# W1's first two columns of each own half in passes of 384 and of 128 tokens, the filler's pause removed

## The chip, the cores and the metric

The kernel runs on all 8 cores of one Trainium2 chip. Cores 0 to 3 (die 0) take the first sequence, cores 4 to 7 the second. The metric is device time in microseconds of the slowest core. Engines: TensorE (PE; PEld is its weight load), VectorE (DVE), ScalarE (ACT), GpSimd (POOL), SyncE (SP, which only issues DMAs).

## The reference

One layer: a half-weighted feed-forward part, attention, and the feed-forward part again, on (2, 4096, 2048) in float32.

```python
x = x + 0.5 * ffn(layernorm(x))
x = x + attn(layernorm(x))          # 16 heads, latent keys and values of 64, causal
x = x + 0.5 * ffn(layernorm(x))

def ffn(x):
    h = relu(einsum('bsd,de->bse', x, W1) + b1)
    alpha = softmax(einsum('bse,ek->bsk', h, W2) + b2)      # 8 experts
    vx = einsum('krd,bsd->bskr', V, x)                      # rank 64
    uvx = einsum('kdr,bskr->bskd', U, vx)
    return einsum('bsk,bskd->bsd', alpha, uvx)
```

## The kernel before

Each core computes keys and values of its whole sequence (8 blocks of 512 tokens, a = 0 to 7, phase 1), and the outputs of its own 8 tiles of 128 tokens (phase 2). The second feed-forward part of the own tiles is done in two halves of 512 tokens: a = 8 (tiles 0 to 3) and a = 9 (tiles 4 to 7).

All engines walk through one list, `ORDER`, of tokens (stage, a, b, part), and each issues what is its own in that order, with semaphores between engines. So the place of a token in the list is its place in the queue of each engine that it concerns. The stages of the text: `S`, one attention step (576 in all; scores of 128 keys for 4 heads x 128 queries, then ScalarE's exponential); `CV`, four matmuls of 65 columns with the result; `MK` the mask of a diagonal step and `CE` the normalisation of a head group, both on VectorE; `CT` (transposes of a tile's context), `QT` (two, transposes of queries, copied by VectorE), `A` (a small matmul); `WO` the output projection; `F3`, `FR`, `FN`, `XH` the layer norm of an own tile on VectorE and ScalarE; `X3` brings a normalised tile, transposed, into `x3t`, by DMA for tiles 0 to 6 (L1623) and by TensorE and a VectorE copy for tile 7 (L789, L1287). Then `W1` (16 columns of 128, each 16 matmuls in 4 parts, L685; relu into `hb` on VectorE for a = 8, L1183, on ScalarE for a = 9, L1330), `Z`, `V` (L730), `SP` (VectorE, L1043, releases V's bank), `T` (transposes of `sp`, L742, copied by VectorE, L1056) and `U` (L769).

Phase 2's attention is filled up by `spread` (L195): the steps `S` of tiles 3 to 7 (480 of them, `S` 96 to 575) stand in the list, and the filler (`WO`, `own`, `x3`, `W1`, `V`, some `U`) is put between them in proportion to its cost (`COST`, L163; 4 where none is given, which is four matmuls of 512 columns). `GAP` has cost 16 and no work: it makes the list pause between `X3` of tile 3 and the first `W1` part. `CT`, `QT`, `A` have due steps, and are put in at the next step at which the filler is at the first part of something (`first_part`, L171). A normalised tile comes at least 5 steps after its `F3`, its `X3` at least 6 (`AFTER`).

PSUM: while the steps run, `S` has banks w0, w1 and m2, and all filler (with `QT`, `CT`, `A`) has m0 and m1 in turn; a token waits until the one before it on its bank was read (`free_of`, `PRIOR`, `RELEASE`). Behind the last step five banks go round. W1's weights come from `w1_d` into four slots `w1r`: SyncE refills a slot when the column that used it is done, for the column four further on (L1495, issued from the `W1` token).

Behind the last step the list goes on: U of a = 8, `WO` 7, tile 7's norm, the rest of U, `X3` 7, and the whole of a = 9.

## Time and profile before

| | us |
|---|---|
| three runs, median | 1382.29 |
| lowest, highest | 1379.41, 1387.47 |
| profiled execution, its own time | 1393.84 |
| its span on the slowest core (core 0) | 1392.3 |
| spans of cores 1 to 7 | 1386.6, 1379.1, 1370.0, 1384.3, 1374.4, 1382.4, 1372.9 |
| VectorE busy, share of the span | 588.4, 42% |
| ScalarE busy, share of the span | 534.6, 38% |

Attention of tiles 3 to 7 ends, on core 0, near 1283 us; the second own half's W1 begins at 1303.48. The table by stretch has the length, each engine's busy time with its instruction count in brackets, the granted TensorE clock as a share of full speed, the share of the DMA engines and GB/s. In order of time, a line is start, duration, engine, line, operation, output and inputs, shapes and count; in brackets at its end the idle time of the engine before it and what ended it. A busy TensorE matmul has a modelled end, some 0.16 us behind the start of the next; differences of starts are what the text works with. Some matmul records are missing: a group of four may show as x3 with a later start.

### The profile page before, as it was taken

What the parts mean: (1) busy time and instruction counts of PE and PEld (TensorE: products, weight loads), DVE (VectorE), ACT (ScalarE), POOL (GpSimd) and SP (SyncE); (2) the same over time, 40 slices, a digit from 0 to 9 for tenths busy, and PEclk for the clock granted to TensorE, in tenths of its full rate; (3) what the DMA queues carried; (4) which work ended last, traced back from release to release, by engine and by line L of the source; (5) the groups of instructions that cost most, each with busy time, mean ns of one, the idle gap of its engine ahead of it and who ended that gap; (6) DMA issues with size and microseconds to landing.
All of it is one profiled execution on the core that took longest, in us unless ns stands there. A gap on an engine that the chain in (4) does not pass through costs nothing.

```text
span 1392.3 us, 27798 instructions; the slowest of 8 cores (1370.0 to 1392.3 us)
## 1 busy us (share of the span) xinstructions
PE 1286.4 (92%) x9409; PEld 672.2 (48%) x9579; DVE 588.4 (42%) x1133; ACT 534.6 (38%) x997; POOL 93.0 (7%) x143
## 2 busy tenths in 40 slices
PE   3977999989989999999899999998999999989998
PEld 2434545545545444444354444455555555555444
DVE  5122263553644634645434327655553141125304
ACT  3330222332231222322221200476887788776110
POOL 3000100010110000100000000212011010000000
PEclk9998999999999999999999999999999999999999
DMA  9998763996995995997996715413461112225763
GB/s 217 194 193 139 130 186 102 171 180 165 172 254 115 192 203 128 194 224 148 245 246 157 188 50 150 94 37 118 114 191 62 62 62 66 89 47 174 249 213 121
DMA packets 154118, 210.30 MB, mean 151 GB/s; under 512 B 90112, under 2 KB 98560, under 8 KB 150144
## 3 DMA queue, kind: packets, MB, share of 16 engines
q1 hardware_dynamic: 138720, 167.59, 48.1%
q0 software_dynamic: 15264, 40.93, 18.0%
q8 instruction: 83, 1.36, 0.4%
q14 instruction: 51, 0.42, 0.1%
HBM read 174.44 MB, written 46.14 MB: 158 GB/s over the span
## 4 chain that ended last, share of the span: by engine, by line
PE 68%; DMA 14%; SPq 6%; DVE 5%; issue 4%; ACT 1%; another core or an unknown queue 1%; POOL 0%; DVEq 0%; ACTq 0%; POOLq 0%
PE ps_w L664 19%; PE ps_m L719 6%; PE ps_m L685 6%; PE ps_w L899 6%; PE ps_m L769 6%; DMA xa<-xt 5%; SPq L1523 4%; PE ps_m L957 4%; PE ps_m L857 4%; DMA w1s<-w 3%; PE ps_m L899 3%; DMA x2n_d<-xn 3%; PE ps_x L932 3%; PE ps_kv L932 2%; PE ps_kv L724 2%
## 5 line engine op out<-in xcount | busy, mean ns | idle before, releaser
L664 PE MATMUL ps_w<-xh,w1s 128*128 128x512 bf16 x1987 | 458.7, 381 | 10.0 <-DMA w1s<-w 6.0
L664 PEld LDWEIGHTS ps_w<-xh,w1s 128*128 128x128 bf16 x2048 | 195.1, 98 | 238.6 <-issue 21.0
L1330 ACT ACTIVATE hb<-ps_w,cf_sb 128x512 bf16<-128x512 f32 x135 | 92.2, 683 | 456.2 <-PE ps_w L664 307.2
L769 PE MATMUL ps_m<-uw,sT 128*128 128x512 bf16 x569 | 141.2, 379 | 8.9 <-DVE x1buf L1074 3.6
L899 PE MATMUL ps_w<-w1s,kt_sb 65*128 65x512 bf16 x384 | 142.8, 383 | 5.1 <-DVE w1s L1241 1.1
L719 PE MATMUL ps_m<-vw,xh 128*128 128x512 bf16 x492 | 138.6, 382 | 2.9 <-DVE sp L1043 2.9
L724 PE MATMUL ps_kv<-wkv_sb,xh 128*128 128x128 bf16 x512 | 112.6, 220 | 14.2 <-DMA vw<-varr 13.1
L1074 DVE SCALAR_TENSOR_TENSOR xa<-ps_m,sg,xa 128x512 f32<-128x512 f32 x96 | 71.5, 744 | 103.2 <-PE ps_m L769 89.9
L1387 ACT ACTIVATE vupt_sb<-ps_w 128x512 bf16<-128x512 f32 x179 | 104.4, 600 | 26.9 <-PE ps_kv L932 17.2
L1387 ACT ACTIVATE q2l_sb<-ps_w 128x512 bf16<-128x512 f32 x179 | 104.5, 599 | 24.7 <-PE ps_kv L932 13.3
L685 PE MATMUL ps_m<-xh,w1s 128*128 128x512 bf16 x373 | 92.9, 379 | 2.4 <-ACT vupt_sb L1387 0.9
L719 PEld LDWEIGHTS ps_m<-vw,xh 128*128 128x128 bf16 x512 | 50.4, 98 | 76.5 <-issue 18.7
L769 PEld LDWEIGHTS ps_m<-uw,sT 128*128 128x128 bf16 x588 | 54.2, 98 | 64.6 <-issue 10.0
L899 PE MATMUL ps_m<-w1s,kt_sb 65*128 65x512 bf16 x192 | 73.8, 384 | 1.3 <-ACT q2l_sb L1387 0.4
L980 DVE BATCH_NORM_STATS2 st<-xsb 128x6 f32<-128x512 f32 x108 | 66.7, 678 | 10.4 <-DMA xsb<-xt 10.4
L1079 DVE BATCH_NORM_STATS2 st<-xa 128x6 f32<-128x512 f32 x96 | 66.6, 694 | 9.9
L1321 ACT ACTIVATE xn<-xsb,nb,rr 128x1024 bf16<-128x1024 f32 x54 | 66.6, 1234 | 8.4 <-DMA xh<-xn 4.5
L957 PE MATMUL ps_m<-w1s,xh 128*128 128x512 bf16 x221 | 58.9, 388 | 7.3 <-DMA w1s<-wop_d 3.6
L857 PE MATMUL ps_m<-w1s 128*128 128x512 bf16 x256 | 61.9, 385 | 0.6 <-DVE a L1173 0.5
L1466 POOL TENSOR_TENSOR xh<-cb_sb,qsum 128x512 bf16<-128x512 bf16 x32 | 33.0, 1060 | 436.2 <-DVE t L1223 391.0
L1387 ACT ACTIVATE vupt_sb<-ps_m 128x512 bf16<-128x512 f32 x93 | 55.7, 599 | 16.4 <-PE ps_x L932 8.6
L1387 ACT ACTIVATE q2l_sb<-ps_m 128x512 bf16<-128x512 f32 x93 | 55.8, 600 | 10.4 <-PE ps_m L899 4.9
(169 smaller groups left out, 1416.7 us busy)
## 6 DMA issues: line engine op xcount, KB each, us to landing
xa<-xt SPq DMA_DIRECT2D x128, 256.0 KB, 7.0
xsb<-xt SPq DMA_DIRECT2D x54, 512.0 KB, 9.3
w1s<-w_d SPq DMA_DIRECT2D x32, 512.0 KB, 3.7
x_d<-x1buf SPq DMA_DIRECT2D x12, 1024.0 KB, 6.8
w1s<-w POOLq DMA_DIRECT2D x16, 512.0 KB, 38.7
mix<-wq POOLq DMA_DIRECT2D x32, 256.0 KB, 9.4
mix<-wop POOLq DMA_DIRECT2D x32, 256.0 KB, 10.0
w_d<-w1s SPq DMA_DIRECT2D x16, 512.0 KB, 10.3
```

Of the source, the lines that this page charges most:

```text
L664: mm = t.matmul(pw[:, :], w1s[:, 2048 * b + 128 * k:2048 * b + 128 * k + 128], xh[a % 2][:, 512 * k:512 * k + 512], start=(k == 0), stop=( ...
L685: mm = t.matmul(pw[:, :], w1r[i % 4][:, 128 * k:128 * k + 128], x3t[:, k, :], start=(k == 0), stop=(k == 15))
L719: mm = t.matmul(pv[:, :], lhs, vw[:, 512 * k:512 * k + 512], start=(k == 0), stop=(k == 15))
L724: t.matmul(ps_kv[:, 128 * b:128 * b + 128], lhs, wkv[:, 128 * k:128 * k + 128], start=(b == 0 and k == 0), stop=False, skip_group_check=True)
L769: mm = t.matmul(pu[:, :], sl[:, 128 * c:128 * c + 128], uw[:, 2048 * c + 512 * nn: 2048 * c + 512 * nn + 512], start=(c == 0), stop=(c == 3))
L857: mm = t.matmul(bank_of(key)[:, :].rearrange("p (h l) -> p h l", h=8), x2t[a % 2][:, 128 * k:128 * k + 128], wqv[:, 8 * b:8 * b + 8, k, :] ...
L899: mm = t.matmul(pw[:, :], kt_sb[:, 128 * i:128 * i + 128], qat[j % 2][:, 512 * hg:512 * hg + 512], start=True, stop=not extra)
L932: mm = t.matmul(ps_cv[c % 2][:, 65 * hh:65 * hh + 65], probs_of(n)[:, 128 * hh:128 * hh + 128], vtok[:, 65 * i:65 * i + 65], start=(first ...
L957: mm = t.matmul(bank_of(key)[:, :], cvt[a % 4][:, 128 * c:128 * c + 128], wb[:, 2048 * c + 512 * b: 2048 * c + 512 * b + 512], start=(c == ...
L1074: v.scalar_tensor_tensor(dst, bank_of(key)[:, :], sg[a % 3][:, g:g + 1], xa[i % 4][:, :], ALU.mult, ALU.add).then_inc(S['x1'], 1)
L1330: s.activation(hb[b % 4][:, :], pw[:, :], AF.Relu, bias=b1[:, b:b + 1]).then_inc(S['relu'], 1)
L1387: s.activation(probs_of(a), bank_of(key)[:, :], AF.Exp).then_inc(S['ex'], 1)
```

## The change

The two first columns of each own half leave the stage `W1`. `first_columns(a)` gives tokens `WA` (both columns, four parts each, on tokens 0 to 383) and `WB` (one token a column, 16 matmuls on tokens 384 to 511). `WA` waits for tiles 0 to 2 of the half alone, `WB` for its last tile. In the filler `WA` and `WB` follow `X3` of tile 3, and `GAP` is gone; a `WA` part costs 3, a `WB` 4. For a = 9 `WA` stands before `X3` 7 and `WB` behind it. Each has a PSUM bank and a relu of its own (signals `wa`, `rla`), `Z`'s first group waits for both, and SyncE refills the slots of columns 0 and 1 at `WB`.

```diff
--- before.py
+++ after.py
@@ -136,6 +136,13 @@
     return o
 
 
+def first_columns(a):
+
+
+    return ([('WA', a, m, p) for m in range(2) for p in range(4)],
+            [('WB', a, m, 0) for m in range(2)])
+
+
 def v_parts(a):
     v = [[('V', a, t, p) for p in range(4)] for t in range(4)]
     z = [('Z', a, 3, 0)]
@@ -161,7 +168,7 @@
 
 
 COST = {'QS': 0, 'QL': 0, 'QM': 0, 'XH': 0, 'F3': 0, 'FR': 0, 'FN': 0, 'SP': 0, 'A': 1, 'Z': 2, 'ZT': 1,
-        'T': 1, 'X3': 0, 'GAP': 16, 'CT': 2, 'QT': 2}
+        'T': 1, 'X3': 0, 'WA': 3, 'CT': 2, 'QT': 2}
 LAG = 3
 Q_AFTER = ((('QX', 2), ('QN', 3), ('QR', 5), ('QL', 8), ('QM', 11)),
            (('QX', 1), ('QN', 2), ('QR', 3), ('QL', 5), ('QM', 8)))
@@ -169,7 +176,7 @@
 
 
 def first_part(tok):
-    if tok[0] in ('Q', 'WO', 'W1', 'V'):
+    if tok[0] in ('Q', 'WO', 'W1', 'V', 'WA'):
         return tok[3] == 0
     return tok[0] != 'Z'
 
@@ -243,8 +250,7 @@
                 if d > c:
                     later(d, tok)
                     continue
-            if tok[0] != 'GAP':
-                o.append(tok)
+            o.append(tok)
     o += [tok for _, tok in late]
     late = []
     while due or fill:
@@ -300,7 +306,8 @@
     for j in range(3):
         fill += (wo[j + 1][:2] + own[j] + wo[j + 1][2:6] + x3[j]
                  + wo[j + 1][6:])
-    fill += own[3] + x3[3] + [('GAP', 0, 0, 0)] + w1_parts(8, 0, 8) + wo[4]
+    wa, wb = first_columns(8)
+    fill += own[3] + x3[3] + wa + wb + w1_parts(8, 2, 8) + wo[4]
     fill += w1_parts(8, 8, 9) + own[4] + w1_parts(8, 9, 16) + v_parts(8)
     fill += x3[4] + wo[5] + own[5] + u8[:2] + x3[5]
     fill += wo[6] + own[6] + u8[2:3] + x3[6]
@@ -308,8 +315,9 @@
     for n in range(576, 576 + LAG):
         o += behind(n)
     o += u8[3:6] + [('CT', 7, 0, 0)] + u8[6:9] + wo[7]
-    o += own[7] + u8[9:] + x3[7]
-    o += w1_parts(9, 0, 16) + v_parts(9) + u_parts(9)
+    wa, wb = first_columns(9)
+    o += own[7] + u8[9:] + wa + x3[7] + wb
+    o += w1_parts(9, 2, 16) + v_parts(9) + u_parts(9)
     return o
 
 
@@ -332,6 +340,9 @@
         if st in stages and (st, a, b) not in d:
             d[(st, a, b)] = len(d) + 1
     return d
+
+
+N_WAB = count_of('WA', 'WB')
 
 
 N_B1, N_R1, N_W1, N_Z = (count_of(s) for s in ('B1', 'R1', 'W1', 'Z'))
@@ -381,6 +392,7 @@
            'WM': ('wme', one(count_of('WM'))), 'Q': ('qe', N_Q),
            'QT': ('qte', N_QT), 'A': ('ae', N_A), 'CT': ('cte', N_CT),
            'WO': ('x2', N_WO), 'X3': ('x3e', N_X3), 'W1': ('relu', N_W1),
+           'WA': ('rla', N_WAB), 'WB': ('rla', N_WAB),
            'T': ('st_', N_T),
            'KM0': ('km2', one(count_of('KM0'))),
            'KM1': ('km4', one(count_of('KM1'))),
@@ -413,7 +425,7 @@
             name = 'S'
         elif st == 'W1' and a < 8:
             name = 'W'
-        elif st in M_STAGES or (st in ('W1', 'T') and a >= 8):
+        elif st in M_STAGES or (st in ('W1', 'T', 'WA', 'WB') and a >= 8):
             name = 'M' if i < FIRST_S else 'B' if i < FINAL_S else 'C'
         elif st in ('KT', 'WU', 'T'):
             name = 'X'
@@ -428,7 +440,7 @@
 
 BANK, PRIOR = place_banks()
 
-SIGNALS = ('b1', 'r1', 'lnx', 'st', 'nb1', 'xh', 'w', 'relu', 'z',
+SIGNALS = ('b1', 'r1', 'lnx', 'st', 'nb1', 'xh', 'w', 'wa', 'rla', 'relu', 'z',
            'zte', 'sm', 'ez', 'v', 'sp', 'tp', 'st_', 'u', 'kvf',
            'x1', 'b2', 'fz', 'lnf', 'r2', 'fzv', 'kve', 'kn', 'kt', 'kte',
            'xh2', 'x2p', 'x1st', 'wm', 'wme', 'fold', 'wue',
@@ -667,20 +679,36 @@
                             xh[a % 2][:, 512 * k:512 * k + 512],
                             start=(k == 0), stop=(k == 15))
                     mm.then_inc(S['w'], 1)
+                elif st in ('WA', 'WB'):
+                    pw = bank_of(key)
+                    i = 16 * (a - 8) + b
+                    t0, n = (0, 384) if st == 'WA' else (384, 128)
+                    if p == 0:
+                        t.wait_ge(*free_of(key))
+                        t.wait_ge(R['wrl'][i % 4], 16 * (i // 4 + 1))
+                    ks = range(4 * p, 4 * p + 4) if st == 'WA' else range(16)
+                    for k in ks:
+                        if b == 0 and k % 8 == 0:
+                            tiles = range(3) if st == 'WA' else (3,)
+                            for j in [4 * (a - 8) + c for c in tiles]:
+                                c = N_XN[('XH', 8 + j, k // 8)]
+                                if j == 7:
+                                    t.wait_ge(S['x3e'], 1 + k // 8)
+                                else:
+                                    t.wait_ge(R['xnd'][(c - 1) % 3],
+                                              16 * moved(c))
+                        mm = t.matmul(pw[:, 0:n],
+                                      w1r[i % 4][:, 128 * k:128 * k + 128],
+                                      x3t[:, k, t0:t0 + n],
+                                      start=(k == 0), stop=(k == 15))
+                    if ks[-1] == 15:
+                        mm.then_inc(S['wa'], 1)
                 elif st == 'W1':
                     pw = bank_of(key)
                     i = 16 * (a - 8) + b
                     if p == 0:
                         t.wait_ge(*free_of(key))
                         t.wait_ge(R['wrl'][i % 4], 16 * (i // 4 + 1))
-                    if b == 0 and p in (0, 2):
-                        for j in range(4 * (a - 8), 4 * (a - 8) + 4):
-                            n = N_XN[('XH', 8 + j, p // 2)]
-                            if j == 7:
-                                t.wait_ge(S['x3e'], 1 + p // 2)
-                            else:
-                                t.wait_ge(R['xnd'][(n - 1) % 3],
-                                          16 * moved(n))
                     for k in range(4 * p, 4 * p + 4):
                         mm = t.matmul(pw[:, :],
                                       w1r[i % 4][:, 128 * k:128 * k + 128],
@@ -690,6 +718,8 @@
                         mm.then_inc(S['w'], 1)
                 elif st == 'Z':
                     t.wait_ge(S['relu'], N_W1[('W1', a, 4 * b + 3)])
+                    if a >= NB and b == 0:
+                        t.wait_ge(S['rla'], N_WAB[('WB', a, 1)])
                     if a == 0 and b == 0:
                         t.wait_ge(S['w2l'], 16)
                     if b == 0 and a > 0:
@@ -1177,12 +1207,20 @@
                     v.tensor_reduce(amin[:, :], a_sb[a % 2][:, :], axis=AX.X,
                                     op=ALU.min).then_inc(S['am'], 1)
                 elif st == 'W1' and a == 8 and p == 3:
-                    n = N_W1[key]
-                    v.wait_ge(S['w'], n)
-                    v.wait_ge(S['z'], (n - 1) // 4)
+                    v.wait_ge(S['w'], N_W1[key])
+                    v.wait_ge(S['z'], 4 * a + b // 4)
                     v.tensor_scalar(hb[b % 4][:, :], bank_of(key)[:, :],
                                     b1[:, b:b + 1], 0.0, ALU.add,
                                     ALU.max).then_inc(S['relu'], 1)
+                elif st == 'WB' and a == 8 or (
+                        st == 'WA' and a == 8 and p == 3):
+                    v.wait_ge(S['wa'], N_WAB[key])
+                    v.wait_ge(S['z'], 4 * a)
+                    t0, n = (0, 384) if st == 'WA' else (384, 128)
+                    v.tensor_scalar(hb[b][:, t0:t0 + n],
+                                    bank_of(key)[:, 0:n], b1[:, b:b + 1],
+                                    0.0, ALU.add, ALU.max).then_inc(
+                                        S['rla'], 1)
                 elif st == 'XH' and a >= NB:
                     n = N_XN[key]
                     v.wait_ge(S['fzv'], a + 1)
@@ -1322,13 +1360,20 @@
                                  AF.Identity, bias=nb1[:, g:g + 1],
                                  scale=rr1[:, g:g + 1]).then_inc(S['xh2'], 1)
                 elif st == 'W1' and (a < NB or (a == 9 and p == 3)):
-                    n = N_W1[key]
-                    s.wait_ge(S['w'], n)
-                    if n > 4:
-                        s.wait_ge(S['z'], (n - 1) // 4)
+                    s.wait_ge(S['w'], N_W1[key])
+                    if a > 0 or b > 3:
+                        s.wait_ge(S['z'], 4 * a + b // 4)
                     pw = bank_of(key)
                     s.activation(hb[b % 4][:, :], pw[:, :], AF.Relu,
                                  bias=b1[:, b:b + 1]).then_inc(S['relu'], 1)
+                elif st == 'WB' and a == 9 or (
+                        st == 'WA' and a == 9 and p == 3):
+                    s.wait_ge(S['wa'], N_WAB[key])
+                    s.wait_ge(S['z'], 4 * a)
+                    t0, n = (0, 384) if st == 'WA' else (384, 128)
+                    s.activation(hb[b][:, t0:t0 + n], bank_of(key)[:, 0:n],
+                                 AF.Relu, bias=b1[:, b:b + 1]).then_inc(
+                                     S['rla'], 1)
                 elif st == 'ZT':
                     n = N_ZT[key]
                     s.wait_ge(S['sm'], 6 * (n - 1) + 2)
@@ -1594,9 +1639,12 @@
                         load_w1r(b - 8)
                     elif b < 14:
                         load_x2t(b - 12)
-                elif st == 'W1' and a >= NB and p == 3:
+                elif st == 'WB' or st == 'W1' and a >= NB and p == 3:
                     i = 16 * (a - 8) + b
-                    y.wait_ge(S['w'], N_W1[key])
+                    if st == 'WB':
+                        y.wait_ge(S['wa'], N_WAB[key])
+                    else:
+                        y.wait_ge(S['w'], N_W1[key])
                     if i + 4 < 32:
                         load_w1r(i + 4)
                 elif st == 'Q' and p == 3 and (b == 1 or a == 7):
```

## Rows read from the trace of the kernel before

**Rows 1.** Page, part 1: busy time, share of the span, instructions.

```profile
PE 1286.4 (92%) x9409; PEld 672.2 (48%) x9579; DVE 588.4 (42%) x1133; ACT 534.6 (38%) x997; POOL 93.0 (7%) x143
```

**Rows 2.** TensorE in order of time, core 0, pause: start us, us, engine, line, operation.

```profile
1028.94 1.03 PE L957 MATMUL ps_m<-w1s,xh 128*128 128x512 bf16 x4
1037.02 0.38 PE L899 MATMUL ps_w<-w1s,kt_sb 65*128 65x512 bf16 x1
1037.51 0.38 PE L899 MATMUL ps_w<-w1s,kt_sb 65*128 65x512 bf16 x1
1038.89 0.81 PE L685 MATMUL ps_m<-xh,w1s 128*128 128x512 bf16 x3 [0.88 <-ACT vupt_sb L1387]
```

**Rows 3.** The same, V stage of the first own half and the `WO` behind it.

```profile
1225.16 0.38 PE L742 MATMUL ps_m<-cb_sb,sp 128*128 128x128 bf16 x4
1227.10 0.81 PE L730 MATMUL ps_m<-vw,xh 128*128 128x512 bf16 x3 [1.56 <-DVE sp L1043]
1235.22 0.28 PE L932 MATMUL ps_kv<-vtok,q2l_sb 128*128 128x65 bf16 x4
1235.34 0.39 PE L742 MATMUL ps_m<-cb_sb,sp 128*128 128x128 bf16 x4
1238.02 1.57 PE L957 MATMUL ps_m<-w1s,xh 128*128 128x512 bf16 x4 [1.95 <-DVE sp L1043]
```

**Rows 4.** Table by stretch, core 0: length, busy PE, PEld, DVE, ACT, POOL, clock, DMA.

```profile
1020.47:1029.16 8.69, 8.54 (x88) 4.84 (x87) 4.37 (x7) 7.56 (x16) 0.00 (x0) 1.00 0.44 83
1029.81:1038.89 9.08, 7.36 (x82) 5.13 (x81) 4.09 (x9) 8.40 (x18) 0.00 (x0) 1.00 0.74 240
```

**Rows 5.** TensorE in order of time, first W1 matmuls on cores 1 and 2.

```profile
1032.19 1.02 PE L685 MATMUL ps_m<-xh,w1s 128*128 128x512 bf16 x4 [0.68 <-DMA xh<-xn]
...
1023.76 1.86 PE L685 MATMUL ps_m<-xh,w1s 128*128 128x512 bf16 x4 [0.56 <-DMA xh<-xn]
```

**Rows 6.** VectorE at tile 3's normalisation; landing of its transposed loads (L1623).

```profile
1034.33 1.53 DVE L1190 TENSOR_SCALAR xn<-w1s,r,nb 128x1024 bf16<-128x1024 f32 x2 [0.18 <-DVE nb L1143]
...
DMA to landing us min/median/max: 3.1/3.2/3.3
```

**Rows 7.** TensorE in order of time, core 0, head of the second own half.

```profile
1301.66 1.06 PE L789 MATMUL ps_m<-cb_sb,xn 128*128 128x128 bf16 x16
1303.48 3.61 PE L685 MATMUL ps_w<-xh,w1s 128*128 128x512 bf16 x15 [0.76 <-DVE xh L1287]
```

**Rows 8.** Line 789 alone: engine, operation, count, ns least/median/most, first and last start.

```profile
L789 PEld LDWEIGHTS ps_m<-cb_sb,xn x144: 95/98/152, 18.2 to 1302.4; 128*128 128x128 bf16 x144
L789 PE MATMUL ps_m<-cb_sb,xn x144: 216/219/314, 18.2 to 1302.5; 128*128 128x128 bf16 x144
```

**Rows 9.** TensorE in order of time, V stage: core 4 (V 3), core 5 (WO 5).

```profile
1217.42 1.71 PE L730 MATMUL ps_m<-vw,xh 128*128 128x512 bf16 x4 [1.34 <-DVE sp L1043]
...
1220.68 1.02 PE L957 MATMUL ps_m<-w1s,xh 128*128 128x512 bf16 x4 [1.96 <-DVE sp L1043]
```

**Rows 10.** VectorE in order of time, core 0, V stage.

```profile
1225.72 0.42 DVE L1056 COPY sT<-ps_m 128x512 bf16<-128x512 bf16 x1 [9.36 <-PE ps_m L742]
1226.06 0.68 DVE L1043 TENSOR_TENSOR sp<-ps_m,al 128x512 bf16<-128x512 f32 x1
1236.24 0.41 DVE L1265 TENSOR_TENSOR xa<-xa,cb_sb 128x512 bf16<-128x512 bf16 x1
1237.20 0.68 DVE L1043 TENSOR_TENSOR sp<-ps_m,al 128x512 bf16<-128x512 f32 x1
```

**Rows 11.** Who waited for whom, TensorE, 960 to 1283: us, times, longest.

```profile
PE ps_m L957 <- DVE xh L1272: 0.5, 1, 0.5
```

**Rows 12.** Table by stretch, columns as in rows 4, behind the wait of `WO` 5.

```profile
1237.00:1242.00 5.00, 3.98 (x24) 2.03 (x26) 0.87 (x2) 1.73 (x4) 0.00 (x0) 0.66 0.87 224
```

**Rows 13.** VectorE, copies of tile 7's transposes.

```profile
1302.66 1.27 DVE L1287 COPY xh<-ps_m 128x1024 bf16<-128x1024 bf16 x2
```

**Rows 14.** W1 column refills (L1495) of the second own half, to landing.

```profile
DMA to landing us min/median/max: 3.3/4.0/5.5
```

## The prediction

> **What bounds the kernel now.** I read the page first. TensorE is busy for most of the span [rows 1]; no other engine comes near, so a microsecond counts where TensorE stands idle in front of work that it could do, or where it runs slower than it can. The change touches two places: the head of W1 for the first own half, inside attention, and the head of W1 for the second own half, behind attention. So next I read the table by stretch and the order of time on TensorE at both.
>
> The first place is the pause. From the end of the last `WO` part (start 1028.94 us, four matmuls) to the first W1 matmul TensorE runs only `S` and `CV` [rows 2]. The reader should see two things there: the `S` steps follow each other in 0.49 us (1037.02, 1037.51), and there is a wait of its own in front of W1. A step costs TensorE 0.216 us for the `S` matmul of 512 columns (four such take 1.03, one 0.38: 0.65/3) and 0.12 us for its four `CV` matmuls (1235.22 to 1235.34 in [rows 3]), 0.338 us in all. The other 0.15 us of each step is ScalarE, whose exponentials fill 8.40 of the 9.08 us [rows 4]. In the dense stretch before it TensorE has 8.54 of 8.69 us [rows 4]: there TensorE is the bound, and filler put between steps makes no step wait.
>
> The wait in front of W1 is on the transposed load of tile 3. On core 1 the releaser is named, 0.68 us, DMA `xh<-xn` [rows 5]; core 0 names ScalarE [rows 2] and shows x3 instead of x4, so one matmul record is missing and W1 really began 0.22 us earlier, at 1038.67. VectorE starts to normalise tile 3 at 1034.33, and a transpose lands 3.1 to 3.3 us behind its issue [rows 6].
>
> **The change, part by part.** The planner spreads the filler of tiles 3 to 7 by cost: a part with s units ahead of it comes out at step c = 3 + 477 s / T, rounded up, which is `S` 96 + c. T is 583 before. The pause (16) goes, and the two columns cost 8 x 3 + 2 x 4 = 32, what they cost before, so T becomes 567. All positions below are worked out in that way.
>
> *The pause.* W1's first part goes from s = 144 (c = 121, `S` 217) to s = 128 (c = 111, `S` 207). The stretch between WO's end, 1028.94 + 4 x 0.216 = 1029.80, and 1038.67 is 8.87 us. It holds 16 steps (`S` 202 to 217) with 64 `CV` matmuls, 16 x 0.338 = 5.41 us of work. TensorE is thus idle for 3.46 us. After the change these steps have filler between them, as in the dense stretch, which leaves some 0.1 us of its own. **Gain 3.4 us.**
>
> What could be late next: the 384-token pass needs tile 2. Its normalisation begins at `S` 192 and the pass at `S` 207, 15 steps of about 0.6 us (0.34 and 477 steps for 567 units of 0.216 us) or 9 us. Tile 3 took 1038.67 - 1034.33 = 4.34 us from the same point, so 4.7 us are left over. The 128-token pass comes at s = 152, c = 131, `S` 227; tile 3 is now normalised at `S` 212, again 15 steps and 9 us. Both waits are covered. SyncE waits for `WB` before it refills w1r slots 0 and 1, but column 4 is four columns of spread filler away.
>
> *The short passes.* 16 transposes, each with weights of its own and 128 moving columns, take 1.06 us [rows 7]: less one duration of 0.22 [rows 8] that is (1.06 - 0.22)/15 = 0.056 us apiece. On a straight line between that and 0.216 us for 512 columns, 384 columns take 0.163 us. A pair makes 0.219 us instead of 0.216; over 64 pairs **0.2 us are lost**. No row shows such passes under W1 weights. Below nothing the cost can't be, since the streamed columns are the same. Above, if none of the weight load (98 ns, [rows 8]) were hidden behind 128 columns, 64 x (0.098 - 0.056) = 2.7 us; I take the low end, as the transposes load weights for each matmul too. The Trainium skill, TensorE: Matmul & The Clock Gate, section Back-to-back issue gap, has about 81 ns per matmul of 128 columns in a stream of weight load and matmul. By it the loss would be an estimated 1.8 us; this trace's transposes don't agree.
>
> *Banks.* The filler has two banks in turn; two tokens more keep the turn for what follows. `QT` 5 now falls between `WA` 1 and `WB` 0 at `S` 226, one step ahead of `WB` 0, which takes the bank of its first half. That copy is on VectorE and takes some 0.7 us; behind it TensorE has the second `QT` half and one step. No row shows this; the bounds are none and the 0.76 us of [rows 7], where TensorE waits for the same kind of copy. I take **0.2 us lost**. VectorE gets two more short relu instructions; it is idle most of this stretch.
>
> *Later filler is moved against the steps.* Three waits of TensorE on VectorE depend on what stands between. (1) `T` 0 of the V stage and `V` 3: before, both at c = 404, with nothing in between (1225.16 to 1227.10, [rows 3]). Core 4 shows the same wait at 1.34 us with four records [rows 9], core 0 lacks one. After: `T` at s = 473, c = 401, `V` 3 at 402, so a step of **0.34 us** fills it. (2) `T` 1 and `WO` 5: before at c = 417 and 418, `S` 514. In that step VectorE has the mask and the normalisation of a head group (1236.24 to 1237.20, [rows 10]) in front of `SP` 3, which releases the bank. `T` 1 began at 1235.34, `WO` 5 at 1238.02: 2.68 us. After they are at 416 and 417, ahead of both. Then it is as with `T` 0, where `SP` starts 0.90 us behind `T` (1226.06) and `V` 3 truly starts at 1226.88, 1.72 us behind. **Gain 0.96 us.** (3) `CT` 3, `A` 5, `WO`: before at c = 73, 74, 75, after at 71, 75, 78 with a `WO` part directly behind `CT` on the other bank; the wait listed as 0.5 us [rows 11], with a record missing, goes. **Gain 0.3 us.** Others may come in the same way; I put 1 us either side into the range.
>
> *The clock.* Behind the wait (2) the granted clock is 0.66 in 1237 to 1242 us [rows 12]: of 5 us some 3.4 at the lower level (1.2 GHz), and the four matmuls at 1238.02 take 1.57 us instead of 1.03. That loses 1.7 us. Core 2 also has the low level behind the pause (1.86 us for four, [rows 5]), core 4 behind wait (1) (1.71), while core 5 has it not even behind 1.96 us [rows 9]. With (2) down to about 1 us idle, shorter than wait (1) is today, I expect that core 0 keeps the full clock: **gain 1.7 us**; the bounds are 0 and 3.4 (a core with two).
>
> *The second own half.* Before: transposes of tile 7 from 1301.66, copies from 1302.66 (VectorE was behind with U's sums), W1 at 1303.48 [rows 7, 13]; idle 1.82 - 0.90 = 0.92 us. The two passes now stand in front of the transposes, but these still stand directly in front of the 128-token pass, and so does the copy. I work it out: VectorE is free, the copy can start 0.56 + 0.22 = 0.78 us behind the first transpose (with four transposes it was 0.56, 1225.16 to 1225.72 in [rows 3, 10], and there are eight), takes 0.68, and the matmul follows 0.14 later: 1.60 - 0.90 = 0.70 us idle. `WB`'s eight matmuls on the first half last only 0.45 us, while the second copy is 0.59 behind the first: 0.14 more. So 0.84 against 0.92, **nothing**. W1's slots are refilled two columns later: column 4 is wanted 0.9 + 6.9 = 7.8 us behind the refill's issue, and these land in 5.5 us at most [rows 14].
>
> Sum: -3.4 - 0.34 - 0.96 - 0.3 - 1.7 + 0.2 + 0.2 = -6.3 us. The profiled execution took 1393.84 us (span 1392.3, and 1.5 around it), 0.8% above the median 1382.29 of three runs (1379.41 to 1387.47), and would become 1387.5; from the median 1376.0.
>
> **Rivals.** *Only the pause is won.* The clock still falls once, or `WO` 5 waits as long as before: -3.4 - 0.3 + 0.4 = -3.3 us, 1379.0. For it: the low level comes behind waits of 1.34 us on one core and not on others, so the link is loose.
> *Weight loads show.* If the short passes can't hide their loads, 2.5 us more than in my sum: 1378.5. Against it: the transposes of [rows 7].
> *The pause moves and isn't won.* If ScalarE were the real bound of the attention steps, the idle time would only be spread: about 1382. Against it: 0.60 us per step of TensorE, 0.49 of ScalarE.
> *Slower: the late refill.* In the second half slot 0 is refilled behind `WB` 0. From a landing of 7.8 us on, W1's column 4 waits; to undo the gain takes 14 us, and 25 us would give 1376 + 17 = 1393. Against it: 5.5 us at most.
> *More is won.* If the slowest core loses the low clock twice, 1374.
>
> **How the numbers follow.** Forecast 0.47; only the pause 0.25; weight loads 0.06; nothing won 0.11; slower 0.05; more 0.06. A measurement of this kernel tells about 0.5% (6.9 us) from no change. The forecast, -0.46%, stands just inside; noise puts two fifths of it outside, with the better case and a little of the next: faster 0.30, same 0.65, slower 0.05. The range reaches from the better case with noise, 1371.5, to short of no gain, 1381.0.
>
> **What would show it.** Right: no stretch of bare `S` and `CV` between the last `WO` 3 part and the 384-column matmuls; no wait on DMA there or at `WB` 0; `WA` at 0.163 and `WB` at 0.056 us per matmul; `WO` 5 idle by about 1 us, and a granted clock of 1.00 behind it; a wait near 0.7 us on VectorE's copy, now between transposes and `WB` 9. Wrong: `WB` 0 waiting on DMA, steps 0.49 us apart with filler between, a new wait at `QT` 5 over 0.5 us, W1 9 column 4 waiting on its load.

## The result, and the profile after

| | before | after |
|---|---|---|
| median, us (20 runs each, same chip) | 1382.16 (1376.23 to 1478.32) | 1379.34 (1370.24 to 1586.93) |
| profiled execution, us; its span | 1393.84; 1392.3 | 1378.93; 1377.3 |
| spans of the eight cores, us | | 1357.6 to 1377.3 |

The ratio is 0.9957, with a 95% interval of 0.9937 to 0.9976: 5.9 us faster, at least 3.3 and at most 8.7. The medians alone differ by 2.8 us; they are taken over all runs, disturbed ones among them, which the ratio leaves out. 5.9 us is 0.43%, inside the band of 0.5% that I had called "same".

The first part of the page after, to be read against [rows 1]:

```profile
span 1377.3 us, 27951 instructions; the slowest of 8 cores (1357.6 to 1377.3 us)
PE 1281.2 (93%) x9476; PEld 673.7 (49%) x9643; DVE 592.6 (43%) x1135; ACT 535.0 (39%) x999; POOL 94.0 (7%) x143
```

One share of TensorE's time has gone from 92 to 93%. More can't be read there: the slowest core of the two executions lies 15 us apart, while the cores of one execution differ by 20 us among themselves through what happens ahead of attention. So I read the rest by stretches between two instructions that both kernels have.

The bare stretch is gone. On TensorE, core 1, in order of time (start, us, engine, line, operation), the first columns now stand among the steps:

```profile
1000.41 1.03 PE L987 MATMUL ps_m<-w1s,xh 128*128 128x512 bf16 x4
...
1002.42 0.81 PE L700 MATMUL ps_m<-xh,w1s 128*128 128x384 bf16 x4
...
1004.09 0.81 PE L700 MATMUL ps_m<-xh,w1s 128*128 128x384 bf16 x4
...
1016.32 1.05 PE L700 MATMUL ps_m<-xh,w1s 128*128 128x128 bf16 x16 [0.25 <-issue]
...
1018.84 1.05 PE L700 MATMUL ps_m<-xh,w1s 128*128 128x128 bf16 x16
```

The last `WO` part of tile 3 (1000.41) is followed by the first part of `WA` 2.0 us after its start, with no wait on a DMA. Before, 9.7 us lay between the same two starts (1028.94 to 1038.67 on core 0), and a wait for tile 3's transposed load ended them [rows 2, 5]. Four matmuls of 384 columns take 0.81 us, thus 0.81 less one duration of about 0.33 over three: 0.16 apiece. Sixteen of 128 columns with a weight load each take 1.05: (1.05 - 0.22)/15 = 0.055 apiece, as the transposes of [rows 7].

The V stage of core 1, which answers to [rows 3, 9]:

```profile
1195.77 1.02 PE L760 MATMUL ps_m<-vw,xh 128*128 128x512 bf16 x4 [0.98 <-DVE sp L1073]
...
1206.44 1.02 PE L987 MATMUL ps_m<-w1s,xh 128*128 128x512 bf16 x4 [0.89 <-DVE sp L1073]
```

`V` 3 waits 0.98 us where it waited 1.34, `WO` 5 waits 0.89 where it waited 1.95. On VectorE of the same core, the counterpart of [rows 10]:

```profile
1205.27 0.42 DVE L1086 COPY sT<-ps_m 128x512 bf16<-128x512 bf16 x1 [9.65 <-PE ps_m L772]
1205.61 0.68 DVE L1073 TENSOR_TENSOR sp<-ps_m,al 128x512 bf16<-128x512 f32 x1
1206.21 0.42 DVE L1303 TENSOR_TENSOR xa<-xa,cb_sb 128x512 bf16<-128x512 bf16 x1
```

The mask (L1303) now stands behind the gated product (L1073) that frees the bank; before, mask and normalisation stood between the copy and that product. Behind the wait the clock stays up. The table by stretch for core 0, whose `WO` 5 starts at 1219.12, has the columns of [rows 12]:

```profile
1218.00:1223.00 5.00, 4.11 (x44) 2.33 (x43) 2.73 (x7) 3.08 (x7) 0.00 (x0) 1.00 0.90 275
```

1.00 in place of 0.66.

But there is a new wait, of a `CV` on a mask. From the list of who waited for whom (us, times, longest), core 1:

```profile
PE ps_kv L962 <- DVE xa L1303: 1.3, 1, 1.3
PE ps_m L760 <- DVE sp L1073: 1.0, 1, 1.0
PE ps_m L987 <- DVE sp L1073: 0.9, 1, 0.9
PE ps_w L700 <- DVE xh L1325: 0.5, 1, 0.5
```

and VectorE and then TensorE of that core in order of time around it:

```profile
1104.91 0.64 DVE L1249 TENSOR_TENSOR mix<-xsb 128x1024 bf16<-128x1024 bf16 x1
1105.65 1.22 DVE L1253 TENSOR_REDUCE nq<-mix 128x16 f32<-128x1024 bf16 x1
...
1107.61 2.99 DVE L1228 TENSOR_SCALAR xn<-x1buf,r,nb 128x1024 bf16<-128x1024 f32 x2 [0.18 <-DVE nb L1173]
1110.53 1.25 DVE L1303 TENSOR_TENSOR xa<-xa,cb_sb 128x512 bf16<-128x512 bf16 x1
```

```profile
1110.20 0.38 PE L929 MATMUL ps_w<-w1s,kt_sb 65*128 65x512 bf16 x1
1111.93 0.28 PE L962 MATMUL ps_kv<-vtok,xa 128*128 128x65 bf16 x4 [1.34 <-DVE xa L1303]
```

With the filler earlier, the normalisation of tile 4 (L1228, two instructions, 2.99 us) has slid in right behind the chain that prepares tile 7's queries (L1245 to L1261). Mask 25 (step 364) comes behind both, and `CV` waits for it. It is there on all eight cores.

In the second half (core 1, order of time), against [rows 7]:

```profile
1265.77 1.02 PE L799 MATMUL ps_m<-uw,sT 128*128 128x512 bf16 x4 [1.53 <-DVE sT L1086]
...
1269.22 5.36 PE L700 MATMUL ps_m<-xh,w1s 128*128 128x384 bf16 x32
1274.42 0.61 PE L819 MATMUL ps_w<-cb_sb,xn 128*128 128x128 bf16 x8
1274.87 0.61 PE L819 MATMUL ps_m<-cb_sb,xn 128*128 128x128 bf16 x8
1275.97 1.20 PE L700 MATMUL ps_w<-xh,w1s 128*128 128x128 bf16 x16 [0.50 <-DVE xh L1325]
```

The wait on VectorE's copy stands between the transposes and the 128-token pass, 0.50 in place of 0.76 us. The refills of the W1 columns land at most 5.4 us behind their issue ([rows 14]: 5.5); on core 4:

```profile
DMA to landing us min/median/max: 3.2/4.3/5.4
```

Attention can be taken apart in the same way. Tables of my own, worked out from the instructions in order of time: *attention* here is the time from the normalisation of head group 12 to that of head group 31 on VectorE (L1294, L1256 before), ahead of the pause to the last one. It takes 310.89 us before and 306.91 after, mean of eight cores: 3.98 less. Part of this is the low clock. To see the rest without it, I take one core of before on which the clock never fell (core 5, with [rows 9]) and one of after (core 3), and sum TensorE's idle time by the kind of instruction that it stands in front of:

| idle in front of | `S` | `CV` | `WO` | `V` | `QT` | `W1`, `WA`, `WB` | `A` | `Z` | all | work | length |
|---|---|---|---|---|---|---|---|---|---|---|---|
| before, us | 11.34 | 1.53 | 3.11 | 1.51 | 1.36 | 1.14 | 0.64 | 0.22 | 21.12 | 287.85 | 308.97 |
| after, us | 11.23 | 2.42 | 1.27 | 1.14 | 0.90 | 0.77 | 0.26 | 0 | 18.52 | 288.08 | 306.60 |

Of the 3.98 us, 2.4 are thus idle time (2.6, less 0.2 of dearer work), and the other 1.6 are the clock. One column surprises: `S` waits have not moved, though the pause, whose two head groups held 2.5 us of them, is gone. Three more stretches, from start to start on TensorE, as most cores have them:

| kernel | V 0 of the first half to `WO` 5 | `WO` 5 to last `S` | last `S` to V 0 of the second half |
|---|---|---|---|
| before | 38.92 | 40.28 | 81.63 |
| after | 38.38 | 39.43 | 81.60 |

From `WO` 0 to the end of TensorE's last matmul, mean of all cores, it is 433.23 before and 429.59 after, 3.64 us. That lies inside the interval of the whole kernel's ratio (3.3 to 8.7), so the stages that the change touches can carry it all; whether the other 2 us of the 5.9 are more than scatter stays open, as no stretch shows them.

### The profile page after: what moved, and what is told of

Read it like the earlier page. It is cut to its first block, busy times and chain, and to the rows that moved or that the text cites. A ratio compares the mean times of both kernels' runs of the same rounds, so it can differ in the third digit from the quotient of the medians.

```text
span 1377.3 us, 27951 instructions; the slowest of 8 cores (1357.6 to 1377.3 us)
## 1 busy us (share of the span) xinstructions
PE 1281.2 (93%) x9476; PEld 673.7 (49%) x9643; DVE 592.6 (43%) x1135; ACT 535.0 (39%) x999; POOL 94.0 (7%) x143
## 4 chain that ended last, share of the span: by engine, by line
PE 73%; DMA 12%; SPq 4%; DVE 4%; issue 3%; ACT 1%; another core or an unknown queue 1%; POOL 0%; DVEq 0%; ACTq 0%; POOLq 0%
PE ps_w L676 21%; PE ps_m L749 7%; PE ps_m L799 7%; PE ps_w L929 6%; PE ps_m L713 5%; DMA xa<-xt 4%; PE ps_m L887 4%; PE ps_m L987 4%; DMA w1s<-w 3%; PE ps_m L929 3%; PE ps_x L962 3%; SPq L1568 2%; PE ps_kv L962 2%; PE ps_kv L754 2%; PE ps_w L713 1%
## 5 line engine op out<-in xcount | busy, mean ns | idle before, releaser
L713 PE MATMUL ps_m<-xh,w1s 128*128 128x512 bf16 x332 | 81.9, 379 | 1.2
```

Source lines behind the costliest of these rows:

```text
L713: mm = t.matmul(pw[:, :], w1r[i % 4][:, 128 * k:128 * k + 128], x3t[:, k, :], start=(k == 0), stop=(k == 15))
```

## The experiments

Two theories run through the expectations: that of the prediction, by which each step without filler costs 0.15 us wherever it stands, so that a pause that goes is won; and its rival, by which ScalarE holds attention back in the mean and idle time taken from one place comes back in another. Edits stand against the changed kernel where nothing else is said; where `GAP` comes back, its cost of 16 comes back with it, and lines that only follow from an edit are left out. The ratios are of whole executions against the kernel before. Where the interval holds 1, the ratio tells no change, and what is said rests on the stretches and waits of the profile.

**The second half alone.** The first half as before, with its pause; only tile 7's head is split.

```
-    fill += own[3] + x3[3] + wa + wb + w1_parts(8, 2, 8) + wo[4]
+    fill += own[3] + x3[3] + [('GAP', 0, 0, 0)] + w1_parts(8, 0, 8) + wo[4]
```

> The kernel before with the two passes in the second own half alone; the first half keeps its pause and its full W1 columns. Theory (this part is worth nothing, since the 128-token pass still stands right behind the transposes of tile 7): the stretch from the last S step to the first V matmul of the second half stays within 0.1 us of the 81.63 us of before, and the whole kernel is unchanged; TensorE's wait on VectorE's copy goes from 0.76 to 0.50 us, and the passes give the rest back. Rival (the passes hide the copy, or the later refill of the weight slots costs): the stretch is shorter by 0.7 us or more, or longer by over 0.3 us with a wait on the W1 load.

Ratio to before 1.0005 (0.9976 to 1.0033). Last `S` to V takes 81.60 us against 81.63. On core 7:

```profile
1295.03 1.20 PE L700 MATMUL ps_w<-xh,w1s 128*128 128x128 bf16 x16 [0.50 <-DVE xh L1330]
```

A quarter of a microsecond less of wait is paid back by the shorter passes: (32 x 0.163 + 32 x 0.056) - 32 x 0.216 = 0.1 us, and the issue between the two shapes. The second half is worth nothing, as predicted.

**The split with the pause kept.**

```
-    fill += own[3] + x3[3] + wa + wb + w1_parts(8, 2, 8) + wo[4]
+    fill += own[3] + x3[3] + [('GAP', 0, 0, 0)] + wa + wb + w1_parts(8, 2, 8) + wo[4]
```

> The changed kernel with the pause (cost 16) back in front of the 384-token passes. Theory (most of the gain is the pause itself plus the shift of later filler, not the split): against the changed kernel attention is longer by 2.6 us of bare steps, by 0.36 us at V 3, 1.06 at WO 5 and 0.3 at CT 3, and shorter by the new 1.34 us wait on the mask of tile 6, 3.0 us in all; the wait on the DMA in front of W1 stays gone. The low clock behind WO 5 comes back on most cores, 1.7 us on each. Rival (the split is what pays): it keeps most of the changed kernel's gain and differs from it by under 1 us.

Ratio 1.0009 (0.9977 to 1.0041). Attention takes 310.58 us, 0.3 less than before and 3.7 more than after. The head group that holds the end of the pause takes 10.09 us against 10.91, 0.8 less: the wait for tile 3's load is gone by the split alone. So the rival, by which the split is what pays and this kernel stays within 1 us of the changed one, is refuted: the rest of the change's gain in attention needs the filler behind to move up. Its `WO` 5 (core 1) is where it was before:

```profile
1205.56 1.86 PE L988 MATMUL ps_m<-w1s,xh 128*128 128x512 bf16 x4 [1.95 <-DVE sp L1074]
```

1.95 us, and four matmuls in 1.86 in place of 1.02: the low clock behind it.

**The pause moved.** The changed kernel with the pause in front of the V stage, where it protects nothing; what comes later is where it was before.

```
+    fill += w1_parts(8, 8, 9) + own[4] + w1_parts(8, 9, 16) + [('GAP', 0, 0, 0)] + v_parts(8)
```

> The changed kernel with a pause of cost 16 not at tile 3 but behind the last W1 column of the first half, in front of V. Theory (a pause costs 0.15 us a step wherever it stands, and the waits at V 3 and WO 5 hang on where the tokens stand among the steps): no bare steps at W1, about 13 bare steps in front of V with 2.0 to 2.6 us idle; the waits at V 3 and WO 5 are again 1.34 and 1.95 us, and the low clock is back behind WO 5. Rival (these waits got shorter through the split or through the missing pause as such): they stay at 0.98 and 0.89 us.

Ratio 1.0009 (0.9984 to 1.0034), attention 310.97 us. `V` 3 and `WO` 5 wait 1.34 and 1.95 us again, and behind `WO` 5 the clock falls on six of eight cores: these two waits hang on where the tokens stand, and not on the split. On core 1 the bare steps of the new pause look like those of the old one:

```profile
1176.55 0.38 PE L930 MATMUL ps_m<-w1s,kt_sb 65*128 65x512 bf16 x1
1176.77 0.28 PE L963 MATMUL ps_kv<-vtok,vupt_sb 128*128 128x65 bf16 x4
1177.04 0.38 PE L930 MATMUL ps_w<-w1s,kt_sb 65*128 65x512 bf16 x1
1177.26 0.28 PE L963 MATMUL ps_kv<-vtok,q2l_sb 128*128 128x65 bf16 x4
1177.53 0.38 PE L930 MATMUL ps_w<-w1s,kt_sb 65*128 65x512 bf16 x1
```

0.49 us from `S` to `S`, of which 0.22 + 0.12 is work. Now count all waits of `S` by head group, on one core of each kernel on which the clock did not fall:

| `S` waits, us | groups 17, 18 (old place) | 27, 28 (new place) | all others | all |
|---|---|---|---|---|
| before, core 5 | 2.49 | 1.56 | 7.29 | 11.34 |
| after, core 3 | 0.72 | 1.93 | 8.58 | 11.23 |
| pause moved, core 2 | 0.25 | 3.10 | 8.01 | 11.36 |

Taking the pause out won 1.8 us at its place, and 1.7 came back in all other groups; with the pause moved, the old place has 2.2 us less than before, the new one 1.5 more and the other groups 0.7 more. The sum is 11.2 to 11.4 us each time. What such a wait looks like elsewhere, in after, core 1:

```profile
998.68 0.38 PE L929 MATMUL ps_w<-w1s,kt_sb 65*128 65x512 bf16 x1
...
999.12 0.38 PE L929 MATMUL ps_w<-w1s,kt_sb 65*128 65x512 bf16 x1
...
999.47 0.38 PE L929 MATMUL ps_m<-w1s,kt_sb 65*128 65x512 bf16 x1
...
1000.06 0.38 PE L929 MATMUL ps_w<-w1s,kt_sb 65*128 65x512 bf16 x1 [0.21 <-ACT vupt_sb L1432]
```

Four steps follow each other without a part of four matmuls between them, and the fourth `S` waits for ScalarE to free a bank. Spread over 583 units the filler gives 1.222 units per step, over 567 only 1.189, so that such groups of four come more often. In the kernels' lists, from step 112 to 559, four steps without a matmul of filler between them come 33 times before (beside the pause of 16 steps), 40 times after, and 33 times with the pause moved (beside one of 17). So the idle time comes back, as the rival has it; the experiment with half-sized parts, below, tells why.

**Only the order on VectorE.** From the kernel before: the gated product `SP` 3 of the V stage, which frees the bank that `WO` 5 needs, goes ahead of the mask of step 512 and the normalisation of a head group.

```
 ORDER = phase1_order() + phase2_order()
+ORDER.remove(('SP', 8, 3, 0))
+ORDER.insert(ORDER.index(('MK', 30, 0, 0)), ('SP', 8, 3, 0))
```

> The kernel before; only in VectorE's order the multiplication that frees the bank for WO 5 (SP 3 of the first half) goes ahead of the mask of step 512 and the head group's normalisation. Theory: TensorE's wait at WO 5 falls from 1.95 us to about 0.9 us, and with it the low clock behind it goes, so the stretch from the first V to the last S is shorter by 1.0 us on every core and by 1.7 more on those that had the low clock; about 2.5 us in the mean of the cores. Rival (the low clock doesn't hang on this wait): 1.0 us shorter and the clock falls as often as before.

Ratio 0.998 (0.995 to 1.001). V to `WO` 5 falls from 38.92 to 37.96 us on most cores, and `WO` 5 to the last `S` takes 39.01 on all eight, against 40.28 before on the cores where the clock fell. VectorE and TensorE of core 1:

```profile
1215.14 0.68 DVE L1045 TENSOR_TENSOR sp<-ps_m,al 128x512 bf16<-128x512 f32 x1
1215.74 0.41 DVE L1267 TENSOR_TENSOR xa<-xa,cb_sb 128x512 bf16<-128x512 bf16 x1
```

```profile
1215.96 1.02 PE L959 MATMUL ps_m<-w1s,xh 128*128 128x512 bf16 x4 [1.00 <-DVE sp L1045]
```

Without any split and with the pause in place, attention is 308.76 us, 2.1 less than before: 0.95 of it wait, the rest the low clock, which costs 40.28 - 39.01 = 1.27 us where it falls, and not the 1.7 that I had written. Half of what the change wins in attention can be had by moving one VectorE instruction; the ratio of whole executions alone would not show it.

**Tile 4 one column later.** It moves tile 4's normalisation away from the queries of tile 7.

```
-    fill += w1_parts(8, 8, 9) + own[4] + w1_parts(8, 9, 16) + v_parts(8)
+    fill += w1_parts(8, 8, 10) + own[4] + w1_parts(8, 10, 16) + v_parts(8)
```

> The changed kernel with tile 4's normalisation one W1 column later in the filler (F3 at step 372 instead of 359), so that VectorE doesn't have it together with the chain for tile 7's queries (steps 358 to 369) and the mask of step 364. Theory (the new 1.34 us wait of CV on the mask comes from this meeting, brought about by moving the filler against the steps): that wait falls under 0.3 us and attention is 1.1 to 1.4 us shorter than in the changed kernel. Rival (the wait comes from the relu of the short passes or from something else): it stays.

Ratio 0.9977 (0.995 to 1.0005). From the first W1 part to V it takes 164.3 us against 165.66, on every core: 1.36 less, the size of the new wait. `CV` waits of core 3 fall from 2.42 to about 1.0 us, and attention to 305.39, 1.5 below after. VectorE of core 1:

```profile
1113.85 0.24 DVE L1261 SCALAR_TENSOR_TENSOR t<-qsum,amin,t 128x16 f32<-128x16 f32 x1
1114.15 0.42 DVE L1303 TENSOR_TENSOR xa<-xa,cb_sb 128x512 bf16<-128x512 bf16 x1
```

The mask follows the queries' chain at once.

**The tail, two edits apart.** Tile 7's transposes ahead of both passes; and `T` 3 of the first half ahead of tile 7's normalisation in the list, so that VectorE copies `T` 3 first. TensorE's order stays as it is. The second is for the 1.53 us wait of a `U` part on that copy, which stood there before the change too; in the kernel before, core 1:

```profile
1291.86 1.02 PE L769 MATMUL ps_m<-uw,sT 128*128 128x512 bf16 x4 [1.53 <-DVE sT L1056]
```

```
-    o += own[7] + u8[9:] + wa + x3[7] + wb
+    o += own[7] + u8[9:] + x3[7] + wa + wb
```

> The changed kernel with the transposes of tile 7 ahead of the two 384-token passes of the second half instead of behind them. Theory (in the second half the passes hide nothing, as transposes and copy stand right in front of the 128-token pass): now the 5.2 us of the passes cover the copy, the 0.50 us wait and its small second part go, and the stretch from the last S to the first V of the second half falls from 81.60 to about 80.8 us. Rival (the bank or VectorE's backlog brings the wait back elsewhere): it stays within 0.2 us of 81.60.

```
-    o += own[7] + u8[9:] + wa + x3[7] + wb
+    o += u8[9:10] + own[7] + u8[10:] + wa + x3[7] + wb
```

> The changed kernel with T 3 of the first half ahead of tile 7's normalisation in the list, so that VectorE copies it first; TensorE's order is the same. Theory (the 1.53 us wait of U 8 is VectorE's queue, and the work behind it is TensorE's): the wait goes and the stretch from the last S to the first V of the second half falls from 81.60 to about 80.1 us. Rival (the normalisation is then late and the wait turns up in front of the transposes of tile 7): the stretch stays within 0.4 us.

Ratios 0.9993 (0.9958 to 1.0028) and 0.9977 (0.9948 to 1.0007). The first, core 1:

```profile
1275.96 1.06 PE L819 MATMUL ps_m<-cb_sb,xn 128*128 128x128 bf16 x16
1276.85 2.76 PE L700 MATMUL ps_w<-xh,w1s 128*128 128x384 bf16 x16
1279.45 2.76 PE L700 MATMUL ps_m<-xh,w1s 128*128 128x384 bf16 x16
1282.05 1.06 PE L700 MATMUL ps_w<-xh,w1s 128*128 128x128 bf16 x16
```

No wait is left: the long passes cover the copy, and last `S` to V takes 80.80 us in place of 81.60. The second misses its number: 81.03, 0.57 less where I had written 1.5. On core 7 the wait has another releaser:

```profile
1271.98 1.02 PE L799 MATMUL ps_w<-uw,sT 128*128 128x512 bf16 x4 [0.96 <-DVE wkv_sb L1117]
```

The bank is now held by VectorE's sums of U (L1117), which were late all along and hidden behind the first wait.

**Half-sized filler parts.** W1, `WA`, V and `WO` in parts of two matmuls, so that no four steps stand without filler.

```
-        o += [('W1', a, m, p) for p in range(4)]
+        o += [('W1', a, m, p) for p in range(8)]
...
-                    for k in range(4 * p, 4 * p + 4):
+                    for k in range(2 * p, 2 * p + 2):
```

> The changed kernel with the filler of W1, WO and V in parts of two matmuls (of half the cost) instead of four; the same work in total. Theory A (the idle time of the pause came back: where four steps follow each other without filler, the fourth S waits some 0.25 us for ScalarE; 11.3 us of such waits in the changed kernel, 12.1 before, over the steps from tile 3's first head group on): with shorter groups of bare steps these waits fall to under 5 us, and attention is 6 us or more shorter. Theory B (they are the pace of ScalarE over the whole of attention, or come at the diagonal steps): they stay over 9 us.

It confirms where the `S` waits come from and fails on the time. Only two groups of four bare steps are left in the list, and `S` waits fall from 11.3 us to under 4 (mean of the cores). But the ratio is 1.0014 (0.9979 to 1.0048), and attention is 306.60 us long, against 306.91 of after, where I had written at least 6 us less. Positions move again, and VectorE meets filler elsewhere: in front of `WO`, TensorE is idle for 4.1 us on core 1, against 1.3 in after. That core is also the only one on which the clock never fell in attention, and it takes 304.62 us. On core 6:

```profile
983.01 0.59 PE L987 MATMUL ps_m<-w1s,xh 128*128 128x512 bf16 x2 [1.51 <-DVE w1s L1279]
...
997.23 0.59 PE L987 MATMUL ps_m<-w1s,xh 128*128 128x512 bf16 x2 [1.06 <-DVE x1buf L1318]
...
1131.37 0.38 PE L962 MATMUL ps_kv<-vtok,xa 128*128 128x65 bf16 x4 [1.93 <-DVE xa L1303]
1131.56 0.41 PE L962 MATMUL ps_kv<-vtok,q2l_sb 128*128 128x65 bf16 x4
1131.78 1.04 PE L713 MATMUL ps_m<-xh,w1s 128*128 128x512 bf16 x2
```

A mask wait of 1.93 us, and behind it two matmuls in 1.04 us that take 0.59 elsewhere. The granted clock of 1120 to 1140 us is 0.83:

```profile
1120.00:1140.00 20.00, 17.92 (x165) 9.67 (x163) 11.29 (x19) 13.45 (x28) 5.11 (x4) 0.83 0.17 54
```

**The three moves together.** Tile 4 later, the transposes of tile 7 ahead of the passes, `T` 3 ahead of tile 7's normalisation.

> The changed kernel with the three moves together: tile 4's normalisation one W1 column later, the transposes of tile 7 ahead of the 384-token passes, and T 3 ahead of tile 7's normalisation. Theory (the three waits are independent of each other): against the changed kernel attention is 1.3 us shorter, and the stretch from the last S to the first V of the second half 1.4 us (0.8 and 0.6), 2.7 us in all, 0.993 to 0.995 of the kernel before. Rival (with T 3 ahead, tile 7's normalisation is late and its transposes now stand closer, so one saving eats the other): the last stretch gains 0.8 us or less.

Ratio 0.9942 (0.9906 to 0.9977). Last `S` to V 80.21 us, W1 to V 164.3: 1.36 + 1.39 = 2.75 us below after. The three are independent, as I had written.

**These three with half-sized parts of W1, `WA` and V only**, `WO` left whole.

> The same three moves, and in addition the parts of W1 and V (not of WO) with two matmuls instead of four. Theory (the waits of S on ScalarE fall wherever groups of four bare steps become shorter, and the losses of the kernel with all parts fine came from VectorE meetings at WO and at tile 4's normalisation): the S waits fall to under 7 us over the steps from tile 3's first head group on, the stretch from W1 to V is at least 3 us shorter than 164.3 us and that from V to the last S at least 2 us shorter than 77.8 us; 0.989 to 0.991 of the kernel before. Rival (finer parts make new meetings on VectorE that cost as much): attention gains under 2 us against the kernel with the three moves alone.

The best of all: median 1369.23 us, ratio 0.9875 (0.9815 to 0.9935), a little more than the 0.989 to 0.991 expected, and in the profiled execution the slowest core spans 1365.2 us. `S` waits are about 6 us, all idle time on core 4 is 12.9 (after: 18.5), attention 301.09, 5.8 below after. W1 to V takes 161.3 us. The part behind V gained less than I had written, V to the last `S` 1.2 us and not 2. It beats both kernels: its interval lies below that of the changed kernel in the next run too.

**The changed kernel once more**, beside these last two.

> The changed kernel itself once more beside the two others on the same chip. Theory: 0.996 of the kernel before within 0.002; the wait of CV on the mask (1.3 us), at V 3 (0.98) and at WO 5 (0.89) as in the first profile, and full clock behind WO 5 on every core. Rival (the first profile was one of luck with the clock): some cores show the low level there.

Ratio 0.9984 (0.9947 to 1.002), which is 2.2 us and just outside the 0.994 to 0.998 expected; its interval has room for no gain at all. By stretches it is after again (165.66, 38.38, 39.45, 81.60 us, attention 306.70), with the waits as they were and the full clock behind `WO` 5 on every core. So the ratios of whole executions scatter by as much as the change is worth, and the gain is told by the stretches.

## Why the prediction came out as it did

The forecast of 1376.0 was 6.3 us below 1382.29; the ratio gives 5.9, within a range of 1371.5 to 1381.0. That close a fit is in part luck: the stretches carry 3.6 to 4.0 us of it, and the repeat gave 2.2. The total also fits better than its terms do. Term by term, in the prediction's order, from the stretches and waits:

| term | predicted | measured |
|---|---|---|
| pause: bare steps | -2.6 | `S` -0.1, `CV` beside the mask about -0.45: -0.55 |
| pause: wait on tile 3; `QT` 5 at `WB` 0 | -0.84 + 0.2 | `W1`, `WA`, `WB` together -0.37 (0.25 of new issue time at `WB` 0) |
| `V` 3 | -0.34 | 1.34 to 0.98: -0.37 |
| `WO` 5 | -0.96 | 1.95 to 0.89: -1.06 |
| `CT` 3, `A` 5, `WO` on `XH` | -0.3 | rest of `WO` -0.78, `A` -0.38 |
| `QT`, `Z` | none | -0.46 - 0.22 |
| clock | -1.7 | ten low stretches on eight cores, none after: 10/8 x 1.3 = -1.6 |
| short passes | +0.2 | +0.2 (work 287.85 to 288.08) |
| second half | 0 | -0.03 |
| mask 25 | none | +1.34 |

The measured column sums to -0.55 - 0.37 - 0.37 - 1.06 - 0.78 - 0.38 - 0.68 - 1.6 + 0.2 + 1.34 = -4.25; attention says -3.98.

*The pause was mis-sized.* "TensorE is thus idle for 3.46 us. After the change these steps have filler between them, as in the dense stretch, which leaves some 0.1 us of its own. **Gain 3.4 us.**" That holds at those steps, but not for the sum: the gain was about 1 us, nearly all of it the wait on the DMA and its `CV` neighbour. I did not ask what taking out 16 units does to the density of the filler everywhere else. The rival "The pause moves and isn't won", to which I gave 0.11, describes this term. The reason is not the one that I gave it, that ScalarE is full in the mean (it has 0.49 of 0.60 us per step), but that filler comes in parts of four matmuls, and at the fourth of four bare steps `S` waits for ScalarE. Parts of half the size, with which the `S` waits fell from 11.3 us to under 4, show that. Its time (1382) did not come, since the other terms stood.

*One meeting was not foreseen.* I followed three waits that the new positions shorten and stopped there; "Others may come in the same way; I put 1 us either side into the range" stood for the rest. One came, 1.34 us, by itself more than that 1 us. Gains that I had not named or had put too small (`WO` apart from `WO` 5, `A`, `QT`, `Z`) came to 1.84 us where 0.3 stood, and set it off. That was luck too. It could have been found in the trace of before with the same rule for positions: tile 4's normalisation from step 365 to 359, tile 7's queries from 350 to 358, on one engine, with mask 25 behind them.

*The waits behind VectorE came as worked out*, and I had the dependence of the clock on them right, though not its price: with `WO` 5 at 0.9 to 1.0 us no core fell. The price of a fall behind these waits was mostly 1.27 to 1.4 us, not 1.7: 40.28 against 39.01 for the same stretch on cores with and without it. Two falls lasted twice as long and cost 2.8 us. Why the price is lower than worked out wasn't tested; it may be that at the full clock ScalarE would have made TensorE wait for a part of that time.

*The short passes* were priced by [rows 7, 8], and that row held for W1 weights as well. By the Trainium skill (TensorE: Matmul & The Clock Gate, section Back-to-back issue gap), about 81 ns per matmul of 128 columns in a stream of weight load and matmul, they would have lost an estimated 1.8 us. Here the trace does not agree: 16 took 1.05 us, 0.055 apiece, and the measurement decides.

*The slower rival*, the late refill, did not come up: 5.4 us at most.

## What to carry to other kernels

A pause in an interleave can be worth less than its idle time, as here, since the filler that it pressed together is what keeps the other steps apart; look how long the runs of bare steps are, and cut the filler into smaller parts. Each move of filler shifts every later piece against the steps: list, for the shared engine, what stands ahead of each instruction that frees a bank or feeds the next matmul, at the old and the new positions, for worse as well as for better. When one wait is taken away, read what the next releaser of the same bank is, as it may have been late for as long.

## What the runs showed of the hardware

TensorE's clock fell to its lower level (1.2 GHz) behind some waits of TensorE, and more often behind long ones. Behind the 1.95 us wait of `WO` 5 it fell on 25 of 32 cores (before, the second half alone, the pause kept, the pause moved); behind the 1.34 us wait of `V` 3 (shown as 1.56 where a matmul record is missing) on 7 of 40 (these and only the order on VectorE); behind the same two waits at 0.9 to 1.0 us, in the kernels where the change shortened them, on none. With half-sized parts it fell behind the 1.93 us wait on the mask on 7 of 8 cores. But the length of the last wait isn't all of it: at the end of the old pause, where the steps are bare and no wait is longer than 0.9 us, it fell on 4 of 32 cores (before, the second half alone, the pause kept, only the order on VectorE).

One fall behind `WO` 5 or `V` 3 cost 1.27 to 1.4 us of the stretch, and on two of the 25 cores, where it lasted twice as long, 2.8 (41.8 against 39.01 us). A wait of 1.95 us on VectorE with a fall behind it thus cost 3.2 us, and on these two cores some 4.7. Moving one instruction of 0.68 us ahead of two others halved the wait, to 1.00 us, and no core fell behind it.
